# Two late batches of a shared expert, cut into sixteen pieces and woven into the steps of an attention

**Profile.** One profiled execution on the slowest core, in us unless ns is written; L12 is line 12 of the kernel. 1 busy time (PEld: TensorE's weight loads), 2 busy tenths in 40 slices (PEclk: granted clock), 3 DMA queues, 4 the chain that ended last, 5 costly groups with the idle time before them and its releaser, 6 DMA issues.

```text
span 1121.1 us, 17581 instructions
## 1 busy us (share of the span) xinstructions
PE 975.0 (87%) x5316; PEld 783.1 (70%) x5321; DVE 538.8 (48%) x1033; ACT 388.5 (35%) x648; POOL 432.6 (39%) x252
## 2 busy tenths in 40 slices
PE   4388999699999997999999999999999599957563
PEld 3146776478888886888888888888888577722242
DVE  0865774264663342333333333333245348659995
ACT  1121332233232322333223333323223146567593
POOL 2801110037740005481488772962077042125212
PEclk9687998599999998999999999999999856679978
DMA  7920000113420001212134322230032011110038
GB/s 250 344 60 1 39 37 39 75 38 118 146 94 19 0 19 51 104 63 101 49 120 140 129 75 100 69 137 28 19 94 62 1 39 56 38 38 1 0 39 111
DMA packets 49839, 82.41 MB, mean 74 GB/s; under 512 B 5520, under 2 KB 37776, under 8 KB 49808
## 3 DMA queue, kind: packets, MB, share of 16 engines
q0 software_dynamic: 15456, 44.05, 13.1%
q1 hardware_dynamic: 34352, 37.97, 10.3%
HBM read 53.95 MB, written 27.00 MB: 72 GB/s over the span
## 4 chain that ended last, share of the span: by engine, by line
PE 73%; DVE 10%; issue 6%; ACT 4%; DMA 3%; SPq 2%; DVEq 0%; POOL 0%; POOLq 0%; ACTq 0%
PE ps L827 19%; PE ps L788 15%; PE ps L614 10%; PE ps L854 10%; PE ps L799 6%; PE ps L739 4%; PE ps L835 3%; PE ps L711 2%; DMA out_dram<-y_q 2%; DMA raw_down<-in_L_ffn_w_down_dram 1%; PE ps L734 1%; DVE s_lo L1397 1%; PE ps L703 1%; PE ps L842 1%; DVE raw_gate L1225 1%
## 5 line engine op out<-in xcount | busy, mean ns | idle before, releaser
L454 POOL TENSOR_TENSOR ring<-stage,ones_f 128x2048 fp32r<-128x2048 f32 x30 | 109.4, 3646 | 234.9 <-DVEq L127 112.8
L827 PE MATMUL ps<-ring,x_hi 128*128 x624 | 177.6, 406 | 2.3 <-DVE x_lo L1421 2.3
L788 PE MATMUL ps<-sx_hi,ring 128*128 128x512 f32 x512 | 170.4, 398 | 8.3 <-DVE sx_lo L1385 6.1
L456 POOL TENSOR_TENSOR ring<-stage,ring 128x2048 fp32r<-128x2048 f32 x30 | 139.2, 4641 | 2.4
L1411 DVE TENSOR_TENSOR hid<-ps,gelu 128x512 f32<-128x512 f32 x78 | 54.0, 692 | 161.4 <-ACT gelu L1062 161.4
L827 PEld LDWEIGHTS ps<-ring,x_hi 128*128 128x128 f32 x624 | 112.6, 190 | 23.2 <-issue 2.9
L788 PEld LDWEIGHTS ps<-sx_hi,ring 128*128 128x128 f32 x512 | 96.9, 189 | 30.4 <-issue 6.2
L854 PE MATMUL ps<-ring,hT_hi 128*128 x624 | 116.7, 287 | 1.2 <-DVE hT_lo L1415 1.2
L470 POOL TENSOR_TENSOR rstd<-var_eps,neg_half 128x4 f32<-128x4 f32 x32 | 33.5, 1047 | 213.1 <-DVE var_eps L1176 203.9
L1062 ACT ACTIVATE gelu<-ps 128x512 f32<-128x512 f32 x78 | 46.6, 597 | 172.4 <-PE ps L827 172.4
L788 PE MATMUL ps<-sx_lo,ring 128*128 128x512 f32 x256 | 101.7, 397 | 0.0
(11 more groups left out here) (241 smaller groups left out, 1653.6 us busy)
## 6 DMA issues: line engine op xcount, KB each, us to landing
stage<-in_L_ffn_W_dram POOLq DMA_DIRECT2D x24, 1024.0 KB, 6.1
rows_dram<-zeros SPq DMA_DIRECT2D x1, 4992.0 KB, 16.2
xb<-rows_dram SPq DMA_DIRECT2D x39, 128.0 KB, 2.0
y_dram<-y_sb SPq DMA_DIRECT2D x39, 128.0 KB, 1.7
x_sb<-in_x_dram SPq DMA_DIRECT2D x1, 4096.0 KB, 27.6
rowsT_dram<-xn2T SPq DMA_DIRECT2D x8, 512.0 KB, 2.6
sx<-rowsT_dram SPq DMA_DIRECT2D x8, 512.0 KB, 3.2
out_dram<-x_sb SPq DMA_DIRECT2D x8, 512.0 KB, 2.9
```

The lines of the kernel that those rows point to most:

```text
L454: pool.tensor_tensor(out=hi, in0=stage[:, n, :], in1=ones_f[:, 0:1].to_broadcast([P, PIECE]), op=ALU.mult).then_inc(sem("hi_split"), 1)
L456: pool.tensor_tensor(out=lo, in0=stage[:, n, :], in1=hi.bitcast(F32), op=ALU.subtract).then_inc(sem("piece_split"), 1)
L788: ins = pe.matmul(ps[:, 2 * q + m % 2, :], shared_piece(buf, q, part, k, m * P, P), xs[:, k, :], start=(k == 0 and part == 0 and xs is sx_ ...
L827: ins = pe.matmul(ps[:, 2 * half + u, :], xs[:, k, :], ring_flat[:, ds(w + at, HALF)], start=(k == 0 and xs is x_hi and part == 0), stop=( ...
```

**Starting point.**

| | before |
|---|---|
| median of 3 runs | 1124.24 us (1116.9 to 1128.01) |
| profiled execution | 1122.71 us, span 1121.1 us |
| TensorE busy | 975.0 us (87%) |
| VectorE busy | 538.8 us (48%) |
| ScalarE busy | 388.5 us (35%) |
| GpSimd busy | 432.6 us (39%) |
| granted TensorE clock, mean of the span | 0.913 |

**Computes.**

```python
x = x + _L0_xattn_ref(_layernorm(x), ctx, ...)   # 64 keys; products folded ahead in setup
x = x + _L0_ffn_ref(_layernorm(x), ...)          # shared geglu 256->1024->256 + top-1 of 8 experts
x = x + _L1_xattn_ref(_layernorm(x), ctx, ...)   # "attention 1": softmax(QK/16) V
x = x + _L1_ffn_ref(_layernorm(x), ...)          # fake-quantised ffn; its scale needs max|layernorm(x)| of all rows

def geglu(x, w1, w2, w3):
    return jax.nn.gelu(x @ w1, approximate=False) * (x @ w2) @ w3
```

**Change tried.** The barrier between the late shared batches and attention 1 goes. The 16 late chunks are dealt to the steps of attention 1 by a table: three ahead of the first step, then 2, 3, 2, 2, 2, 2 in steps -1 to 4. While chunks run (steps below 5) they have PSUM banks 0 to 3, one each for gate and up and two for the down product, and attention 1 has banks 4 to 7; behind that attention moves to banks 0 to 3 in part. Tiles of attention 1 and the late high and low parts get places of their own in the half of the weight ring that is free by then, and the gathered results a buffer of three batches. The rows for the last block are made in the step of their batch and turned one step later. GpSimd's adding is spread over the steps too. Loops of attention 1 are written out. Attention 0 keeps its instructions. The core of the diff (VectorE's first_stats, first_shift, shift_scores and probabilities do what they did before, on the new tiles and banks, and are cut):

```diff
 LATE = 2
+FILL = {-2: 3, -1: 2, 0: 3, 1: 2, 2: 2, 3: 2, 4: 2}
+WIDE = 5
...
+    def fill(s):
+
+        at = sum(n for step, n in FILL.items() if step < s)
+        return range(at, at + FILL.get(s, 0))
...
-    y_back = nc.alloc_sbuf_tensor_at("y_back", [P, TILES, C], F32, offset=ring_at)
     here = region(arena_at, arena_at + 16 * 1024)
     xn2T = here("xn2T", [P, KC, SEQ], F32)
-    xn3 = xn2
+    here = region(ring_at, half_ring)
+    y_back = here("y_back", [P, 3 * TB, C], F32)
+    late_hi = [here(f"late_hi{n}", [P, SEQ], F32R) for n in range(4)]
+    late_lo = [here(f"late_lo{n}", [P, SEQ], F32R) for n in range(4)]
+    xn1 = here("xn1", [P, TB, C], F32)
+    xn3 = here("xn3", [P, TB, C], F32)
+    xn1T = here("xn1T", [P, KC, SEQ], F32)
+    probs1 = here("probs1", [P, TB, KV], F32)
+    probs1T = here("probs1T", [KV, SEQ], F32)
...
         for i in range(EARLY + 1, B):
             load_rows(i)
-        end_phase(sp, "experts_done")
...
+            if i >= 3:
+                apart(pool, ("y_added", i - 2))
             for t in range(i * TB, (i + 1) * TB):
-                pool.indirect_dma_start(out=y_back[:, t, :], out_offset=None, in_=y_dram,
+                pool.indirect_dma_start(out=y_back[:, t % (3 * TB), :], out_offset=None, in_=y_dram,
                                         in_offset=bass.IndirectOffsetOnAxis(ap=slot[:, t:t + 1], axis=0)).then_inc(sem("y_gathered"), 16)
 
         def combine(i):
-            tiles = slice(i * TB, (i + 1) * TB)
+            tiles, at = slice(i * TB, (i + 1) * TB), i % 3 * TB
             pool.wait_ge(sem("y_gathered"), 16 * TB * (i + 1))
             if i + 1 < B:
                 gather(i + 1)
             pool.wait_ge(sem("s_added"), i + 1)
-            pool.tensor_tensor(out=x_sb[:, tiles, :], in0=x_sb[:, tiles, :], in1=y_back[:, tiles, :], op=ALU.add).then_inc(sem("y_added"), 1)
+            pool.tensor_tensor(out=x_sb[:, tiles, :], in0=x_sb[:, tiles, :], in1=y_back[:, at:at + TB, :], op=ALU.add).then_inc(sem("y_added"), 1)
 
         gather(0)
-        for i in range(EARLY):
-            combine(i)
-        end_phase(pool, "experts_done")
-
-        def attend1(s, _):
-            if has(s + 3):
-                rstd_of("ln2", 0, s + 3)
+        combine(0)
+        rstd_of("ln2", 0, 0)
+        combine(1)
+        for s in range(-1, B):
+            if has(s + 2):
+                rstd_of("ln2", 0, s + 2)
             if has(s):
                 rstd_of("ln3", 1, s)
-            if isinstance(s, int) and s < LATE - 1:
-                combine(EARLY + 1 + s)
-        pool.partition_all_reduce(warm[:, :], neg_half[:, 0:1], P, bass.bass_isa.ReduceOp.max)
-        rstd_of("ln2", 0, 0)
-        rstd_of("ln2", 0, 1)
-        skewed(pool, attend1, 1)
+            if s == 0:
+                pool.partition_all_reduce(warm[:, :], neg_half[:, 0:1], P, bass.bass_isa.ReduceOp.max)
+            if has(s + 3):
+                combine(s + 3)
...
         pe.wait_ge(sem("piece_split"), 3 * (E + 2))
-        for i in range(EARLY, B):
-            shared_batch(i, 1)
-        end_phase(pe, "experts_done")
-
-        attend(1)
+
+
+        def late_up(c):
+            n = EARLY * MC + c
+            if n % MC == 0:
+                pe.wait_ge(sem("sx_lo"), n // MC + 1)
+            for q, name, free in ((0, "s_gate", "s_gelu"), (1, "s_up", "s_hid")):
+                pe.wait_ge(sem(free), n)
+                for k in range(KC):
+                    for part, xs in ((0, sx_hi), (0, sx_lo), (WSET, sx_hi)):
+                        ins = pe.matmul(ps[:, q, :], shared_piece(1, q, part, k, n % MC * P, P), xs[:, k, :],
+                                        start=(k == 0 and part == 0 and xs is sx_hi), stop=(k == KC - 1 and part == WSET))
+                ins.then_inc(sem(name), 1)
+
+        def late_down(c):
+            n = EARLY * MC + c
+            m = n % MC
+            pe.wait_ge(sem("s_lo"), n + 1)
+            if m == 0:
+                pe.wait_ge(sem("s_added"), n // MC)
+            for j in range(TB):
+                for hs, part in ((late_hi, 0), (late_hi, WSET), (late_lo, 0)):
+                    ins = pe.matmul(ps[:, 2 + j // 2, (j % 2) * C:(j % 2 + 1) * C], hs[m % 4][:, j * P:(j + 1) * P], shared_piece(1, 2, part, m, 0, C),
+                                    start=(m == 0 and j % 2 == 0 and part == 0 and hs is late_hi), stop=(m == MC - 1 and j % 2 == 1 and hs is late_lo))
+            ins.then_inc(sem("s_down"), 1)
+
+        def late_chunk(c):
+            late_up(c)
+            if c > 0:
+                late_down(c - 1)
+
+        def rows_first(f):
+            pe.wait_ge(sem("ln2_done"), f + 1)
+            if f > 2:
+                pe.wait_ge(sem("x3T_kept"), min(f - 2, WIDE - 1))
+            pe.wait_ge(sem("at_xT"), after(1, f))
+            for k in range(KC):
+                for j in range(TB):
+                    ins = pe.transpose(ps[:, 4 + k, j * P:(j + 1) * P], xn1[:, j, k * P:(k + 1) * P], ident[:, :])
+            ins.then_inc(sem("at_turned"), 1)
+
+        def probs_turned(b):
+            bank = 7 if b < WIDE else 1
+            pe.wait_ge(sem("at_probs"), after(1, b + 1))
+            if b < WIDE:
+                pe.wait_ge(sem("at_added0"), after(1, b))
+            elif b == WIDE:
+                pe.wait_ge(sem("s_hid"), B * MC)
+            else:
+                pe.wait_ge(sem("at_pT"), after(1, b))
+            for j in range(TB):
+                ins = pe.transpose(ps[0:KV, bank, j * P:(j + 1) * P], probs1[:, j, :], ident[:, :])
+            ins.then_inc(sem("at_p_turned"), 1)
+
+        def values_added(b, half):
+            pe.wait_ge(sem("at_pT"), after(1, b + 1))
+            pe.wait_ge(sem(f"at_added{half}"), after(1, b))
+            for j in range(2 * half, 2 * half + 2):
+                ins = pe.matmul(ps[:, 7 - half, (j % 2) * C:(j % 2 + 1) * C], probs1T[:, j * P:(j + 1) * P], value_o[1][:, b, :],
+                                start=True, stop=True)
+            ins.then_inc(sem(f"at_out{half}"), 1)
+
+        def rows_third(h):
+            bank = 4 if h + 1 < WIDE else 2
+            pe.wait_ge(sem("xn3_ready"), h + 1)
+            if bank == 2:
+                pe.wait_ge(sem("s_added"), B)
+                pe.wait_ge(sem("x3T_kept"), h)
+            else:
+                pe.wait_ge(sem("at_xT"), after(1, h + 3))
+            for k in range(KC):
+                for j in range(TB):
+                    ins = pe.transpose(ps[:, bank + k, j * P:(j + 1) * P], xn3[:, j, k * P:(k + 1) * P], ident[:, :])
+            ins.then_inc(sem("x3_turned"), 1)
+
+        def scores_of(f):
+            bank = 6 if f - 1 < WIDE else 0
+            if bank == 6:
+                pe.wait_ge(sem("at_added1"), after(1, f))
+            elif f - 1 == WIDE:
+                pe.wait_ge(sem("s_gelu"), B * MC)
+            else:
+                pe.wait_ge(sem("at_shifted"), after(1, f))
+            pe.matmul(ps[:, bank, 0:TB * KV], ones_f[0:1, :], score_b[1][:, f * KV:(f + 1) * KV].unsqueeze(1).to_broadcast([1, TB, KV]),
+                      start=True, stop=False)
+            pe.wait_ge(sem("at_xT"), after(1, f + 1))
+            for j in range(TB):
+                for k in range(KC):
+                    ins = pe.matmul(ps[:, bank, j * KV:(j + 1) * KV], xn1T[:, k, j * P:(j + 1) * P], score_w[1][:, k, f * KV:(f + 1) * KV],
+                                    start=False, stop=(j == TB - 1 and k == KC - 1))
+            ins.then_inc(sem("at_scored"), 1)
+
+        for c in fill(-2):
+            late_chunk(c)
+        for s in range(-1, B + 1):
+            f, b, h = s + 1, s, s - 1
+            chunks = list(fill(s))
+            if has(f):
+                rows_first(f)
+            if has(b):
+                probs_turned(b)
+            if s < WIDE:
+                late_chunk(chunks[0])
+                if has(b):
+                    values_added(b, 1)
+                    values_added(b, 0)
+                if has(h):
+                    rows_third(h)
+                if has(f):
+                    scores_of(f)
+                for c in chunks[1:]:
+                    late_chunk(c)
+            else:
+                if s == WIDE:
+                    late_down(LATE * MC - 1)
+                if has(f):
+                    scores_of(f)
+                if has(h):
+                    rows_third(h)
+                if has(b):
+                    values_added(b, 1)
+                    values_added(b, 0)
         pe.wait_ge(sem("x3T_kept"), B)
...
-            shared_batch(i, more=(i + 1 < B))
-        end_phase(act, "experts_done")
-
-        attend(1)
+
+
+        def late_gelu(c):
+            n = EARLY * MC + c
+            act.wait_ge(sem("s_gate"), n + 1)
+            act.wait_ge(sem("s_lo"), n - 1)
+            act.activation(s_hid[n % 2][:, :], ps[:, 0, :], ACT.Gelu).then_inc(sem("s_gelu"), 1)
+
+        def late_high(c):
+            n = EARLY * MC + c
+            act.wait_ge(sem("s_hid"), n + 1)
```

(266 more changed lines are left out.)

108 lines of the change are left out of this document (35 added, 73 removed).

**Predicted.** TensorE was the limit before; woven steps were put at 18.5 us by VectorE and ScalarE waits. Lead-in to 850, step 0 to 872.5, four steps to 946.5, tail to 978: 1124 - 14 = 1110 us, range 1090 to 1128.

**Outcome.** New time over old: 1.0077, so slower.

The changed kernel takes 1134.45 us (median of 20 runs, 1128.34 to 1145.64) where the kernel before takes 1124.63 us (20 runs, 1115.47 to 1135.03). The ratio is 1.0077, with a 95% interval of 1.0049 to 1.0105: slower by about 9 us, where 1110 us had been forecast. The profiled execution is one of the longer ones (1145.64 us): it reaches the late batches 14.3 us later than the execution before did (828.5 against 814.2 us), ahead of anything that the change touches. The four kernels of the experiments, built from the changed one, reach them at 813.3 to 820.6 us, so the change is not what delays them, and all that follows is counted from the start of that stage.

What follows compares the result with a forecast made beforehand.

Steps and rivals of the forecast that it cites:

- the tail: Unwoven steps of attention 1 behind the last chunk: about 31 us, to 978, less than the 34 us from 958 to 992.
- The sum: Predicted timeline of the joined stretches: to about 850, then 872.5, 946.5 and 978 us, saving 14 us of 1124.
- step 0: First full step of attention 1 in the weave, with three chunks: 22.5 us, from about 850 to 872.5.
- The steps of the weave: Steps of attention 1 with late chunks dealt in: estimated 18.5 us a step against TensorE's 15.
- The lead-in: Start of the weave, with three chunks, first statistics and the first step: to last until about 850 us.
- Steps 1 to 4: The four woven steps of attention 1 before the tail: 18.5 us each, from 872.5 to 946.5.
- VectorE's and ScalarE's waits: In each woven step, VectorE must wait for ScalarE's Exp and gelu; estimated step 18.5 us against TensorE's 15.
- VectorE's work: Per woven step: two sets of row statistics, two low parts, two products, softmax and adds, some 14.5 us.
- The alternating tables: ScalarE's Exp and gelu alternate in the woven steps, so a table load of 1.28 us falls twice in a step.
- The clock: TensorE's clock in attention 1: half clock (0.50) removed while chunks keep TensorE dense; full-clock step about 6.5 us of TensorE.
- The way to the other side that was named: VectorE-ScalarE waits take 22 us a step, TensorE's clock drops; woven part ends at 965, attention near 998: 1130 us.

**Why the prediction was wrong.**

The forecast was a gain of 14 us, to 1110 us, within 1090 to 1128 us; the kernel became 9.8 us slower by the medians. The main cause is the order of work around the weave, not the weave: the tail behind it, put in one line per batch, and GpSimd's warming all-reduce, put between a pow and an adding that VectorE needs. With the tail put in another order and the all-reduce moved to where GpSimd was idle, and the weave and its sixteen pieces kept, the kernel took 1112.65 us, a ratio of 0.9889 to the kernel before. That it comes near the 1110 us forecast is in part luck: in the old kernel the all-reduce had held the first pow of attention 1 for 4.87 us, so up to 5 us of this gain could have been had without the weave (an estimate from the old kernel's trace; it was not tried).

**The tail was mis-sized; this step failed most.** It was taken as 31 us, somewhat less than the 34 us of before, as if the unwoven steps were the old steps. It took 47.9 us. In the old kernel the rows for the last block were made and turned one to two steps behind the values, so the next batch's values went ahead of them. The change makes them in the same step: TensorE's values of batch 7 stood behind the turning of batch 6, that behind ScalarE's rows, those behind GpSimd's pow (1.0 us), the statistics and the adding of batch 6. So the values of batch 7 came 12.1 us behind those of batch 6 (989.93 and 1002.07 us), where in the old kernel it was 4.6 us (977.00 and 981.55 us). Some of that is the clock: the values alone took 3.7 us here, at half clock, and 2.0 us there. Putting the rows one step later in the tail, with the order of three engines changed for it and nothing else, took the tail to 39.5 us and the kernel to 1127.92 us, a ratio of 1.0011 against 1.0077. The diff showed all of it: in the steps from 5 on, the turning is written ahead of the values and the rows ahead of the next batch's copies.

**A term was left out: GpSimd's all-reduce.** The sum had no row of GpSimd. The all-reduce that is only there to warm the operation moved from the idle start of attention 1 into step 0, between the pow for batch 0 and the adding of batch 3. It brought a gap of 6.3 us ahead of it and one of 7.2 us behind the gathers, VectorE waited 11.8 us for the adding and TensorE 11.9 us. Moved to idle time of GpSimd, it left a woven part 12.4 us shorter and a kernel of 1121.6 us. The trace before had the warning: behind the all-reduce at 884.14 us the next tensor operation came at 891.27 us, with 6.75 us of idle time that no other engine explains. The Trainium skill (GPSIMD Engine Reference, 2.1 Instruction dispatch) says that the first call to a freshly loaded kernel of GpSimd pays a load of about 6 us that no instruction in the profile shows; the trace agrees, with 6.26 us ahead of the all-reduce, and 5.89 us where it had been moved. The warming itself bought nothing that a trace shows: the all-reduce of the row maxima, the next one, still came 5.90 us behind the last tensor operation ahead of it, and 5.94 us in the old kernel. Leaving the warming out was not tried.

**The steps of the weave came out near their sum, but with another limit, so in part by luck.** The lead-in (the chunks ahead of the first step, and step -1) and step 0 were put at 58.3 us and took 56.2 us (828.5 to 884.7, the start of VectorE's maximum in step 1). Steps 1 to 4 were put at 18.5 us each; by the same mark they took 31.9, 15.7, 16.3 and 19.0 us. The first holds the wait for the all-reduce; with that moved away the four took 17.2, 19.0, 15.7 and 16.3 us, 68.2 us for the 74 us forecast. The forecast had VectorE's and ScalarE's waits as the limit of a step, above TensorE's 15 us. In the two middle steps of the changed kernel TensorE was busy 33.2 of 34 us (917 to 951 us), so TensorE bounds them, and those waits overlap its chunks. VectorE's work, put at some 14.5 us a step, was 11.9 and 11.3 us there: a low part took 0.74 us and not 1.15, and a set of row statistics 2.0 us (1.41 + 0.39 + 0.18) and not near 3.

**The alternating tables were counted as a cost of the step and were not one.** Exp and gelu did change places, with 13 loads of 1.28 us in the stage. With Exp in place of gelu, 12 loads fewer, the stage was 2.3 us shorter and the kernel took 1133.55 us against 1134.45 us.

**The clock was right for the middle of the weave.** Chunks were to hold it up, and the steps from 917 to 951 us ran at 1.00 where attention 1 had run at 0.50. It was not full throughout: from 900 to 917 us, behind the stall, it was 0.63, and over the whole woven part 0.88 (0.92 with the tail and the all-reduce mended), against 0.79 in the same stretch before. TensorE was busy 14.6 us less in the stretch up to step 5. Behind the last chunk the clock fell to 0.50 again, from 980 to the end of the stage.

**The way to the other side that was named, 1130 us, is near the time for another reason.** It had VectorE and ScalarE taking 22 us a step and pulling the clock down, and a tail of 33 us. The middle steps show neither (15.7 and 16.3 us at a clock of 1.00), and the tail took 47.9 us.

Added up: against the sum, the woven part came out 4.8 us longer (137.1 for 132.3 us) and the tail 16.9 us (47.9 for 31). That is 21.7 us of the 24 us between 1110 and 1134 us. Another 1.2 us lie behind the stage: from the last row maximum to the end it was 130.7 us against 129.5 us before, and 130.8 to 131.1 us in the other four kernels; why was not found.

What stays open: with the order mended the tail is still 6 us longer than before (39.5 against 33.4 us). 1.4 us of that are the second product of the last chunk, which lies behind the mark. In that trace TensorE waits 5.1 us for the normalised rows of the last batch, whose statistics VectorE now begins only behind the softmax of the same step. That was read, not tried. Nor was it tried how much of the tail the half clock takes.

**What to carry to other kernels.**

When work is woven into a skewed loop, price the steps that are left over on their own, with each engine's order in them: what was one or two steps late in the old loop hides a chain, and one step early shows it. Here the filler kept TensorE's clock up in the middle steps only, and the tail ran at half clock again. Before an all-reduce of GpSimd is moved, look at the idle time on both sides of it in the old trace, and put it where GpSimd waits for others anyway, with a small tensor operation behind it. If it is only there to warm a later call, look first whether that later call starts any sooner for it; here it did not.

**What the runs showed of the hardware.**

- Changing GpSimd from plain tensor operations to the all-reduce took 5.89 to 6.26 us at the warming (the five kernels other than the one before), and going back 6.75 to 7.29 us (all six); both show as "issue" ahead of the next operation. Indirect DMAs issued between the two were not held up (0.30 us between them), so the way back is paid at the first tensor operation.
- The change is paid again each time, not once. In all six traces the all-reduce of the row maxima, the second of an execution, started 5.85 to 6.11 us behind the last pow; in the changed kernel that was 2.1 us behind the row maximum that it waited for (done at 1013.64, all-reduce at 1015.72 us). The third, ahead of which GpSimd had been idle for over 7 us, started 0.14 us behind its row maximum (1085.92 and 1086.06 us): there the change was over before its input came. The kernel before shows the same (timeline of GpSimd):

```profile
986.87 1.01 POOL L470 TENSOR_TENSOR rstd<-var_eps,neg_half 128x4 f32<-128x4 f32 x1 [3.73 <-DVE var_eps L1176]
993.81 0.38 POOL L572 PARTITION_ALL_REDUCE all_max<-row_max  x1 [5.94 <-issue]
...
1055.75 1.28 POOL L591 TENSOR_TENSOR h_all<-up_copy,silu_copy 128x512 f32<-128x512 f32 x1 [6.12 <-ACT up_copy L1117]
1064.13 0.38 POOL L572 PARTITION_ALL_REDUCE all_max<-row_max  x1 [7.10 <-DVE row_max L1448]
```

- A table load of ScalarE took 1.283 us, and gelu began 1.31 us after the load had begun (960.61 to 961.92 us). The Trainium skill (ScalarE: Activation LUTs, What ACT_TABLE_LOAD costs) puts a switch at about 2.66 us with a drain of 1.38 us; this trace shows the load and no such drain behind it.
